# Second feed-forward: shared control matmuls on 64-row halves of the array

**Trace summary.** The page is one execution under the profiler, slowest core; times in us unless marked ns, Lnnn a source line. Parts: engine busy times, 40 slices in busy tenths (PEclk is TensorE's granted clock), DMA queues, the critical chain, the costliest instruction groups (busy, mean ns, idle before and its releaser), DMA issues.

```text
span 1628.7 us, 26190 instructions
## 1 busy us (share of the span) xinstructions
PE 1547.9 (95%) x7190; PEld 883.9 (54%) x7190; DVE 1086.9 (67%) x2444; ACT 988.1 (61%) x2063; POOL 453.2 (28%) x653
## 2 busy tenths in 40 slices
PE   8798899999999999999999999999999989999996
PEld 4344245666666666666666666666666554344442
DVE  5736776777777777777777677777776565564555
ACT  4254566666667666766676666666766454654443
POOL 3400003443334334344344343433443400000000
PEclk9999899999999999999999999999999999999998
DMA  3000000000000000000000000000000200000000
GB/s 101 0 0 1 0 7 11 7 19 12 6 11 18 6 11 6 18 11 6 11 16 8 11 6 18 11 6 11 14 10 8 50 1 0 1 1 0 0 1 26
DMA packets 56073, 18.99 MB, mean 12 GB/s; under 512 B 43896, under 2 KB 55520, under 8 KB 56032
## 3 DMA queue, kind: packets, MB, share of 16 engines
q1 hardware_dynamic: 53392, 17.07, 4.1%
q10 hardware_dynamic: 2640, 1.41, 0.3%
HBM read 9.04 MB, written 1.05 MB: 6 GB/s over the span
## 4 chain that ended last, share of the span: by engine, by line
PE 79%; DVE 9%; ACT 5%; issue 4%; POOL 1%; DMA 0%; DVEq 0%; SPq 0%; ACTq 0%; POOLq 0%
PE bank L1308 16%; PE bank L1295 13%; PE scores_ps L1255 10%; PE scores_ps L1256 8%; PE bank L1244 7%; PE scores_ps L1408 5%; PE bank L1384 3%; PE bank L1408 3%; PE bank L1316 2%; PE bank L1272 2%; ACT AR L584 2%; PE scores_ps L1097 1%; DVE AR L923 1%; PE scores_ps L1205 1%; DVE AR L959 1%
## 5 line engine op out<-in xcount | busy, mean ns | idle before, releaser
L452 POOL TENSOR_SCALAR AR<-AR,rowinv 128x640 f32<-128x640 f32 (+7 forms) x512 | 376.5, 748 | 645.8 <-DVE rowinv L930 645.4
L923 DVE CUSTOM_DVE_ANT_0 AR<-scores_ps,AR 128x640 f32<-128x640 f32 (+7 forms) x512 | 370.4, 755 | 142.7 <-PE scores_ps L1256 134.8
L584 ACT ACTIVATE AR<-AR,negmax 128x640 f32<-128x640 f32 (+7 forms) x512 | 392.1, 769 | 10.0 <-DVE negmax L923 9.1
L1295 PEld LDWEIGHTS bank<-consts,AR 128*128 128x128 f32 x2304 | 264.3, 141 | 153.9 <-issue 96.2
L1295 PE MATMUL bank<-consts,AR 128*128 128x128 f32 x2304 | 326.8, 276 | 12.1 <-DVE AR L959 9.4
L614 ACT ACTIVATE AR<-bank 128x512 f32<-128x512 f32 (+3 forms) x384 | 187.2, 488 | 235.1 <-PE bank L1295 233.6
L1308 PE MATMUL bank<-AR,v_head 128*64 128x512 f32 (+3 forms) x1536 | 290.1, 498 | 0.0
L959 DVE COPY AR<-bank 128x512 f32<-128x512 f32 (+3 forms) x384 | 211.4, 551 | 103.6 <-PE bank L1295 102.6
L1255 PE MATMUL scores_ps<-k_hi,qA 128*128 128x512 f32 (+3 forms) x384 | 154.3, 402 | 7.7 <-DVE negmax L923 7.7
L1308 PEld LDWEIGHTS bank<-AR,v_head 128*64 128x64 f32 x1536 | 93.2, 136 | 114.5 <-issue 95.3
L1255 PE MATMUL scores_ps<-k_hi,qB 128*128 128x512 f32 (+3 forms) x384 | 140.3, 365 | 0.0
(11 more groups left out here) (271 smaller groups left out, 1946.8 us busy)
## 6 DMA issues: line engine op xcount, KB each, us to landing
v_head<-AR SPq DMA_DIRECT2D x32, 256.0 KB, 2.9
AR<-in_L_attn_hidden_states SPq DMA_DIRECT2D x4, 256.0 KB, 4.4
wq<-in_L_attn_W_qkv SPq DMA_DIRECT2D x16, 64.0 KB, 1.8
wk<-in_L_attn_W_qkv SPq DMA_DIRECT2D x32, 32.0 KB, 1.7
wo<-in_L_attn_W_out SPq DMA_DIRECT2D x16, 64.0 KB, 1.7
out<-AR SPq DMA_DIRECT2D x4, 256.0 KB, 2.5
AR<-in_L_wmod SPq DMA_DIRECT2D x2, 384.0 KB, 5.2
AR<-in_L_ffn_expert_w SPq DMA_DIRECT2D x1, 768.0 KB
```

Of the source, the lines that this page charges most:

```text
L452: g.tensor_scalar(probs[c][j][h], probs[c][j][h], rowinv[:, 8 * c + i:8 * c + i + 1], 1.0, ALU.mult, ALU.mult).then_inc(sem("probs_ready"), 1)
L584: A(probs[c][j][h], biased[i % 2][:, 0:width[c][j]], ACT.Exp, scale=-1.0, bias=negmax[:, 8 * c + i:8 * c + i + 1], accum_out=rowsum[:, 8 * ...
L923: V.tensor_tensor_reduce(out=biased[i % 2][:, 0:n], in0=sp_[:, 0:n], in1=bias_tab[h][:, S - n:S], scale=-HEAD ** -0.5, scalar=3e38, op0=AL ...
L1295: t = nc.tensor.transpose(bank[4 + h][:, j * P:(j + 1) * P], probs[c][j][h][:, s * P:(s + 1) * P], ident)
```

**Old kernel.**

| what | value |
|---|---|
| median of 3 runs | 1630.54 us (1627.4 to 1631.42) |
| the profiled execution: its own time | 1630.46 us |
| the profiled execution: span in the profile, mean granted clock of TensorE | 1628.7 us, 0.985 |
| PE matmul busy | 1547.9 us, 95% |
| VectorE, ScalarE busy | 1086.9 us (67%), 988.1 us (61%) |
| the eight rounds of the second feed-forward | 1346.4 to about 1629 us of the span |

**Task.**

```python
for _ in range(2):
    ctx = concat([integrated, v])                       # 256 features
    shared_ctrl = gelu(ctx @ w_s1 + b_s1) @ w_s2 + b_s2 # 256 -> 64 -> 3*128: alpha, beta, gate
    x_shared, v_shared = inl(shared_ctrl, integrated, v, mu)
    # two routed experts of eight: 256 -> 64 -> 3*128, and the same inl on each
    x_next = sw * x_shared + (1 - sw) * x_r
    v = sw * v_shared + (1 - sw) * v_r
    halt = sigmoid(gelu(x_next @ w_h1 + b_h1) @ w_h2 + b_h2)    # 128 -> 32 -> 1
    refined = gelu(x_next @ w_f1 + b_f1) @ w_f2 + b_f2          # 128 -> 256 -> 128
    integrated = integrated + halt * refined * integration_weight
```

**Modification.** The shared control's blocks no longer contract over 128 partitions (two copies at half weight) but over one copy of 64. The first two blocks of a round are issued one after the other, one on rows 0 to 63 and one on rows 64 to 127, each to its own bank. The third block, which exists from round 4 on, moves ahead into `refine_down` of the round before, on rows 0 to 63, just before the halting layer's matmul; with it the waits for its banks move there too. The halting layer's matmul contracts over rows 64 to 127 alone in every round, with its weight column times 0.5. The halving of `s2` on GpSimd is gone.

```diff
--- before.py
+++ after.py
@@ -475,8 +475,7 @@
             pool.wait_ge(sem(f"v_loaded{b}"), 16 * KV_HEADS)
         g.memset(b2f, 0.0).then_inc(sem("late_cleared"), 1)
         pool.wait_ge(sem("late_loaded"), 16 * len(late_loads))
-        link(g.tensor_scalar(s2, s2, 0.5, 1.0, ALU.mult, ALU.mult))
-        link(g.tensor_scalar(h2w, h2[:, 0:1].broadcast_to([P, P]), 0.25, 1.0, ALU.mult, ALU.mult))
+        link(g.tensor_scalar(h2w, h2[:, 0:1].broadcast_to([P, P]), 0.5, 1.0, ALU.mult, ALU.mult))
         link(g.tensor_copy(b2b, b2f))
         for k in (32, 64):
             link(g.tensor_tensor(b2f[k:k + 32, :], b2f[k:k + 32, :], b2b[k:k + 32, :], ALU.subtract))
@@ -1384,23 +1383,34 @@
                     last = MM(bank[7 - i % 2], w, ch(ACC if half else H0, c), start=(half == 0), stop=(half == it))
                 last.then_inc(sem("hid_done"), 1)
 
+        def controls_free(m):
+            if m >= 2:
+                pe.wait_ge(sem("beta_act"), m - 1)
+            if m >= 2 + 3 * NC:
+                pe.wait_ge(sem("alpha_act"), m - 1 - 3 * NC)
+
+        def shared(n, j, rows):
+
+            return MM(bank[3 * (n % 2) + j], s2[rows, j * P:(j + 1) * P], hid_s[rows, :], start=True, stop=True)
+
+        upper, lower = slice(0, HEAD), slice(HEAD, P)
+
         def controls(n):
             c = n % NC
             for s in range(3):
                 m = 3 * n + s
                 bk = 3 * (m % 2)
-                if m >= 2:
-                    pe.wait_ge(sem("beta_act"), m - 1)
-                if m >= 2 + 3 * NC:
-                    pe.wait_ge(sem("alpha_act"), m - 1 - 3 * NC)
+                controls_free(m)
                 if s == 0:
                     pe.wait_ge(sem("hid_gelu"), 5 * n + 1)
                 parts = range(3) if n >= NC else (1, 2)
+                if s == 0:
+
+                    shared(n, parts[0], upper)
+                    last = shared(n, parts[1], lower)
                 for j in parts:
                     fs = slice(j * P, (j + 1) * P)
-                    if s == 0:
-                        last = MM(bank[bk + j], s2[:, fs], hid_s, start=True, stop=True)
-                    else:
+                    if s:
                         MM(bank[bk + j], b2b[0:96, fs], oh_t[0:96, s - 1, c * CH:(c + 1) * CH], start=True, stop=False)
                         for p in range(4):
                             if j == parts[0] and p % 2 == 0:
@@ -1429,7 +1439,10 @@
                 pe.wait_ge(sem("hid_gelu"), 5 * (n + 2) + 4)
             else:
                 pe.wait_ge(sem("f1_gelu"), 2 * n + 2)
-            MM(bank[6], h2w, halt_hid, start=True, stop=True).then_inc(sem("halt_down"), 1)
+            if NC <= n + 2 < 2 * NC:
+                controls_free(3 * (n + 2))
+                shared(n + 2, 2, upper)
+            MM(bank[6], h2w[lower, :], halt_hid[lower, :], start=True, stop=True).then_inc(sem("halt_down"), 1)
             pe.wait_ge(sem("f1_gelu"), 2 * n + 2)
             if n + 2 < 2 * NC:
                 pe.wait_ge(sem("hid_gelu"), 5 * (n + 2) + 5)
```

**After the run.** Run time stayed within half a per cent, down by 0.45%.

The changed kernel takes 1622.44 us (median of 6 runs, 1621.2 to 1625.13) where the kernel before took 1629.32 us in its 6 runs: the medians lie 6.9 us apart. The ratio of the runs is 0.9955, 95% interval 0.9942 to 0.9969, so the kernel is 0.45% faster, by the interval between 5.1 and 9.4 us.

What follows compares the result with a forecast made beforehand. TensorE was taken to set the pace in the eight rounds. Terms of -2.5 us, -5.0 us and +0.9 us, with round 1's 0.6 us not gained, sum to -6.0 us: 1624.5 us, range 1620.5 to 1631.5.

Steps and rivals of the forecast that it cites:

- TensorE sets the pace in the rounds, so its time comes off the end: Eight rounds: matmuls follow almost without a gap, so removed TensorE work shortens the kernel; ideally 12 passages, 10.3 us.
- Rounds 4 to 7 gain 1.24 us each: Rounds 4 to 7: three shared calls and one halting call go from 3.44 to 2.2 us, together -5.0 us.
- Rounds 0 to 3 gain 0.62 us each, less the lone visits: Rounds 0 to 3: 1.72 us becomes 1.1, together -2.5 us; four halting calls without a partner cost +0.9 us.
- 0.24 us for every visit: Each visit to the row halves: about 0.24 us, estimated from column-half pairs, so a pair costs 1.1 us.
- Round 1 gains nothing: Round 1: the matmul behind the integration already waits for VectorE, so that round's 0.6 us is not gained.
- The earlier waits for ScalarE's reads cost nothing: Moved waits for ScalarE's reads: they concern banks read a round earlier and should cost nothing.
- The rival, row halves that do not run together: Row-half calls: each writes all 128 output partitions, so no passage vanishes, 16 visits cost 0.24 us each; 1634.4 us.

Runs made afterwards that it cites:

- the four other kernels with the change: Changed kernel plus one edit each: 64-row calls on one half, 1631.69 us; third block back, 1626.85; lone halting calls on all rows, 1620.34; GpSimd's pass back, 1623.36.

**Why the prediction was right.**

The main cause of the 6.9 us is that matmuls on the two row halves run at the same time. A call of two passes occupies TensorE for 0.86 us, which I call a passage; with two calls side by side, twelve passages, 10.3 us, disappear where TensorE sets the pace. Of these 6.36 us were left in the stretch of the rounds, from the first shared call to the matmul behind the integration of round 6. The rest is lost to visits, each the way from 128-row matmuls to the halves and back, and to one wait for VectorE. With all 64-row calls on one half, the kernel took 1631.69 us, and the stretch 254.24 us against 244.75 with the change and 251.11 before it.

Point by point, against the forecast of 1624.5 us, a sum of -6.0 us:

- *TensorE sets the pace in the rounds, so its time comes off the end.* It did: the medians differ by 6.9 us, with an interval from 5.1 to 9.4. The stretch shrank by 6.36 us; two of the four halting calls without a partner, the lone calls, lie behind it, so the forecast for the stretch alone was -6.5. Of the 2.1 us by which the time came out under the forecast, 1.2 are its starting point: the kernel before has a median of 1629.32 us over six runs, where the first three gave 1630.54.
- *Rounds 4 to 7 gain 1.24 us each.* Between the halting calls of two neighbouring rounds it was 39.78 us (1490.58 to 1530.36) and is 38.52 (1484.53 to 1523.05): 1.26 us. With the third block taken from beside the halting call, 3.38 of the four rounds' 5.0 us went back. That the figure fits so closely is in part luck. Two pairs at the 0.55 us of the next point make 1.1 us; another 0.17 was a gap that the forecast had not seen. Before the change the halting call was followed only 1.03 us later by the refinement's second layer (1530.36 to 1531.39), since the program waits there for ScalarE's work on the last hidden block, which ended at 1531.25 us. The pair's 1.06 us now covers that gap.
- *Rounds 0 to 3 gain 0.62 us each, less the lone visits.* From halting call to halting call the third of these rounds went from 27.21 us to 26.84, a gain of 0.37; with the lone halting call on 128 rows again it was 26.66, so the pair by itself gains 0.55 and the lone visit takes 0.18 back. The forecast had charged 0.24 us for every visit. That price missed both ways: a pair's visit costs 0.31 us (0.86 less 0.55), a lone one 0.18. It was an estimate from column halves, and weak: 0.15 us of it were measured there, the rest was read off a matmul of 0.50 us behind them, and others of its line took 0.47 and 0.49 us behind matmuls on all columns.
- *Round 1 gains nothing, since the matmul behind the integration already waits for VectorE.* From round 1's first shared call to that matmul it was 16.77 us (1368.09 to 1384.86) and is 16.68 (1364.10 to 1380.78): the pair's gain turned into waiting, 0.82 us instead of 0.26. With the calls one behind the other hardly anything was left of that wait.
- *The earlier waits for ScalarE's reads cost nothing.* The third block starts together with the halting call, 0.96 us behind the start of the matmul before it, whose two passes take 0.86; no wait for ScalarE stands ahead of it in the profile. With the third block and its waits back in its own round, the halting call stood 0.95 us behind that matmul (1485.81 to 1486.76), so the extra 0.1 us belongs to the visit.
- *The rival, row halves that do not run together.* It fell: the passes start 0.01 us apart, each to a bank of its own. Its forecast of 1634.4 us is near the 1631.69 us that the kernel took when the two were forced apart.

What the forecast did not hold is the rest of the program, which differs from run to run by as much as the change brings. From the attention's last projection to the first shared call it was 47.52 us in the profile of the changed kernel, 50.42 before the change, and 50.35 to 53.44 in the four other kernels with the change; between 1316 and 1342 us the granted clock lay between 0.80 and 0.96 in them. The dropped GpSimd instruction has no part in that: GpSimd was through with its chain 16 us before TensorE waits for it.

At the end of the program 0.63 us of the gain went back. The second of the lone visits there costs 0.19 us: from the last halting call to the last transposes it was 5.31 us (1619.23 to 1624.54) and is 5.50 (1609.32 to 1614.82). Another 0.42 us lies behind that, in the last transposes and what follows them; before and then after:

```profile
1624.54 0.66 PE L1480 MATMUL scores_ps<-consts,X 128*128 128x128 f32 x4 [2.49 <-DVE X L1064]
1624.50:1626.00 1.50, 0.66 (x4) 0.42 (x4) 0.69 (x1) 0.00 (x0) 0.00 (x0) 1.00 0.00 0
```

```profile
1614.82 1.10 PE L1493 MATMUL scores_ps<-consts,X 128*128 128x128 f32 x4 [2.49 <-DVE X L1063]
1614.80:1616.00 1.20, 1.10 (x4) 0.70 (x4) 0.04 (x1) 0.00 (x0) 0.00 (x0) 0.53 0.00 0
```

Both had waited 2.49 us for VectorE, but the transposes ran at full clock before and at 0.53 of it after. No tie to the change shows: in three of the four other kernels with the change they took 0.66 us, in the fourth 0.92. Half the clock also lasted longer after the change a little earlier in the last round. There the clock had fallen to 1.2 of its 2.4 GHz during TensorE's 6.75 us wait for ScalarE, and the refinement's second layer ran 3.72 us instead of 2.78. That cost nothing, since TensorE had waited 0.71 us for VectorE soon behind it and no longer does: from the matmul that ends the 6.75 us wait to the second call of the next `refine_up` it was 10.27 us (1606.11 to 1616.38) and is 10.28 (1596.18 to 1606.46). Why the clock came back later was not tested. With the lone halting calls on all rows again that layer took 2.74 us, in the other three kernels 3.12 to 3.78, but that is one profile of each.

Two rules of the Trainium skill bear on this. The page "TensorEngine Tiling (Array Packing)" says under "Key Properties", in the section "Tiling Modes", that changing the tiling mode drains the engine. The trace is in line with it. Here are the weights of the round's first shared call, in round 5 of the kernel before and of the changed one:

```profile
1532.76 0.19 PEld L1402 LDWEIGHTS scores_ps<-AR 128*128 128x128 f32 x1 [0.24 <-issue]
```

```profile
1526.02 0.30 PEld L1394 LDWEIGHTS scores_ps<-AR 64*128 64x128 f32 x4 [0.76 <-issue]
```

Before, they begin to load 0.42 us ahead of their matmul at 1533.18, while the 128-row matmul before it still runs; now they begin together with it, at 1526.02. A visit costs 0.2 us for a lone call and 0.3 for a pair. Under "Gotcha 1: PSUM Pressure", in the section "Restrictions and Gotchas", that page of the Trainium skill says that different row tiles write to different banks; the pairs here do so, and the trace shows them side by side. No run here put a pair on one bank.

**What to carry to other kernels.**

When a contraction is padded to 128 rows by keeping the operand twice, two independent ones on 64 rows, each with its own bank, can run at the same time, and that saves time where TensorE sets the pace. Count the passages saved (0.86 us for a call of 512 f32 columns here) and take off 0.3 us for each pair's visit to the halves. A call without a partner pays 0.2 us for the visit and gains nothing, so leave it on all rows. Compare a stretch that begins and ends at the same matmuls: clock and start elsewhere moved these profiles by as much as the change did.

**What the runs showed of the hardware.**

- A pass on 64 rows and 512 columns took as long as one on 128 rows (0.59 us in a row of them, 0.69 for the first of a visit), and a 64-row call behind a pair, on its own, occupied TensorE for 0.85 us against 0.86 on 128 rows; only overlap of the halves saves time.
- Two calls on the two row halves overlapped, 0.01 us apart, although each writes all 128 output partitions: a pair of two-pass calls took 1.06 us against 1.91 with both on one half (1399.34 to 1401.25 in that run), both up to the next matmul's start.
- A lone visit to a half cost 0.2 us, of which 0.1 us lay behind the start of the next matmul, on all rows again. A pair's visit cost 0.31 us: what its round gained was 0.55 us of the 0.86 saved.
